# Key scores and exponentials over pairs of key blocks, a LayerNorm scaling moved to GpSimd, FFN weight loads spread over the steps, and the FFN's norm cut in three

## The chip, the cores and the metric

One Trainium2 chip, 8 cores, each with its own two sequences of the batch of 16 (data parallel, no traffic between the cores). The time is the device time of the slowest core in microseconds, the median of three runs for the kernel before.

## What is computed

One transformer layer, pre-norm, on `x` of [16, 2048, 1024] float32:

```
h = layernorm(x)                        # no weights
latent = h @ Wkvd                       # 256 wide
q = [h @ Wq | rope(h @ Wqr)]            # 16 heads, 64 + 32
k = [latent @ Wku | rope(h @ Wkr)]      # the rotated 32 are shared by all heads
v = latent @ Wvu
s = causal(q k^T / sqrt(96)); m = rowmax(s)
attn = exp(s - m) / (sum exp(s - m) + exp(lobo_log))
x = x + (attn v) @ Wo
g = layernorm(x)
x = x + bitlinear(silu(bitlinear(g, w_gate)) * bitlinear(g, w_up), w_down)
```

`bitlinear` rounds its input row to 8 bits by the row's largest magnitude, and its weight to -1, 0, 1 by the mean magnitude of the whole matrix. INNER is 4096.

## The kernel before, in words

**Stages.** Each core runs prologue(0), attention(0), prologue(1), attention(1), FFN, each between barriers. A prologue makes the transposed hidden states, latent, values, the rotated keys and the projections of the first pair of heads. An attention stage (`stage_attention`, L646) works through 8 pairs of heads of its sequence. The FFN (L1106 to L1381) goes over 32 tiles of 128 rows.

**The order of an attention stage is written out by hand.** All five engines run the same loop `for x in range(NSTEP)` (L697, L856, L960, L990, L1060), and each does at step x what is due there. Nothing but semaphores ties one engine's step to another's. A pair has 80 steps; `m_items` and `e_items` (L583 to L586) list its 80 blocks of row scores and its 80 blocks of key scores, by unit (Q, hd): a query block Q of 512 and one of the pair's two heads, with 4, 4, 8, 8, 12, 12, 16 and 16 blocks. Per step and stream:
- **lag 0, row scores** (L777): 128 queries by up to 512 keys into bank 0 or 1; VectorE takes the row maximum straight from the bank (`maximum`, L882). At a unit's end VectorE takes the minimum of the negated maxima (L896) and GpSimd splits it in three bf16 parts (`split`, L1039).
- **lag 6, transposed maxima** (L844): four 128x128 matmuls into bank 4; ScalarE copies them into the rows 96 to 127 of the queries (L1000), so that the next product has the maximum subtracted.
- **lag 18, projections of the next pair** (L812): ten steps for each half of 512 columns, keys into bank 4 (two matmuls, copied by ScalarE in `k_evict`, L242), queries into bank 5 (eight matmuls, read by VectorE in `q_times_table`, L220, finished by GpSimd in `q_evict`, L227).
- **lag 26, key scores and exponential** (L795, L980): 128 keys by up to 512 queries into bank 2 or 3, then one ScalarE Exp into one of 12 slots of `PT`. A step may not fill a bank until the exponential of two steps before has read it.
- **lag 31, product with the values** (L830): up to four matmuls of 65 columns into bank 6 or 7, by head; after a unit VectorE divides (`normalize`, L902) and SP stores.

Blocks on the diagonal are narrower (512, 384, 256 and 128 queries) and get a mask by a further matmul (L790, L806).

**Work put beside it.** Attention(0) takes sums of magnitudes of the FFN weights in 96 pieces (ScalarE Abs, L1020), and makes the hidden states of the second sequence: statistics (L926), one square root for each four rows (L1012, `next_root`), and scaling in halves of 512 on VectorE (`next_hidden`, L941), stored and loaded transposed later. Attention(1) rounds the same 96 pieces (GpSimd L1091, ScalarE L1027), SP stores them. Every load and store goes through SP's one queue, in the order of its loop. At step 615 of attention(1) SP issues `load_ffn_weights` (L632) in one go: `wosb` (2 MB) and eight loads of 1 MB.

**FFN.** For tile t TensorE runs gate and up products for Q = 0 to 3 (16 matmuls each into `psG` and `psU`, L1223), the output projection of tile t+1 between Q = 1 and Q = 2 (L1230, `psO`), and the down product of tile t-1 (64 matmuls, L1241). `psG` is free again after ScalarE's Silu (L1264), `psU` after VectorE's multiplication (L1324). VectorE does `product(t, 0)`, `product(t, 1)`, then all of `hidden(t + 1)` (residual, statistics, norm, largest magnitude, rounding: L1270 to L1316), `product(t, 2)`, `product(t, 3)`, `rounding(t)`, `output(t - 1)`. ScalarE's square root of tile t+1 (L1252) stands before the Silu of Q = 2.

## Time and profile before

| | us |
|---|---|
| three runs | 2935.34, 2939.36, 2939.74 |
| the profiled execution | 2940.29 |
| its span, first to last instruction, slowest core (6) | 2938.8 |
| attention(0) and attention(1) with its end | 632, 625 |
| FFN from its first gate product | 1490 |
| busy: TensorE, VectorE, ScalarE, GpSimd | 2584.1, 1816.3, 1277.8, 592.1 |

Busy time is an average over stages of different kinds; a stage is read by its own window and its own waits. A wait is booked on the waiting instruction with what released it. A TensorE instruction's busy time contains its latency, so a row of matmuls issued every 0.216 us shows 0.38 us each.

### The profile page before, as it was taken

The numbers are of one execution on the slowest core, as the hardware profiler recorded it, in microseconds if no ns is written. First come the engines' busy times: TensorE is split into PE (matmuls) and PEld (weight loads), VectorE is DVE, ScalarE is ACT, GpSimd is POOL, SyncE is SP. The second block draws the span as 40 slices with busy tenths as digits, with TensorE's granted clock in tenths as the row PEclk, the third lists the DMA queues.
The fourth block names the chain that finished last, engine by engine and source line by source line (L and its number), as shares of the span: only waits on it lengthen the run. The fifth ranks groups of instructions, "written<-read, shape, count | busy, mean of one in ns | idle before, by whom it ended". The sixth has DMA issues, their size and how long they took to land.

```text
span 2938.8 us, 56371 instructions; the slowest of 8 cores (2923.5 to 2938.8 us)
## 1 busy us (share of the span) xinstructions
PE 2584.1 (88%) x16367; PEld 1299.3 (44%) x16578; DVE 1816.3 (62%) x3292; ACT 1277.8 (43%) x2154; POOL 592.1 (20%) x1044
## 2 busy tenths in 40 slices
PE   3888888887888888885599999999999999999997
PEld 1354454454345555553244444444444444444443
DVE  5687887786377777876255455554555545555452
ACT  2588887788478888885211111111111111111110
POOL 4443333331355555552000000000000000000000
PEclk9899999999899999998799999999999999999998
DMA  9456454446044444447322222322223222232222
GB/s 240 113 145 158 118 156 111 140 134 145 30 130 130 132 130 131 132 119 210 106 58 58 51 61 52 67 58 51 61 51 68 58 51 61 51 67 60 51 48 50
DMA packets 395810, 282.22 MB, mean 96 GB/s; under 512 B 312064, under 2 KB 353152, under 8 KB 394624
## 3 DMA queue, kind: packets, MB, share of 16 engines
q1 hardware_dynamic: 395520, 278.60, 37.6%
q8 instruction: 151, 2.47, 0.4%
q14 instruction: 139, 1.14, 0.1%
HBM read 175.78 MB, written 44.04 MB: 75 GB/s over the span
## 4 chain that ended last, share of the span: by engine, by line
PE 38%; DVE 9%; issue 3%; ACT 1%; DMA 1%; DVEq 0%; ACTq 0%; SPq 0%
PE psD L1241 15%; PE psU L1223 11%; PE psG L1223 8%; PE psO L1200 4%; DVE fst L1278 1%; DVE gup L1324 1%; DVE x L1274 1%; DVE fmv L1291 1%; DVE h L1287 1%; DVE h L1303 1%; ACT L1252 0%; DMA gqT<-gupq 0%; ACT fmv L1252 0%; DVE fmv L1282 0%; DVEq L118 0%
## 5 line engine op out<-in xcount | busy, mean ns | idle before, releaser
L891 DVE TENSOR_REDUCE nmx<-S 128x1 f32<-128x512 f32 (+3 forms) x1280 | 751.0, 607 | 187.7 <-PE S L784 107.8
L985 ACT ACTIVATE PT<-S 128x512 bf16<-128x512 f32 (+3 forms) x1280 | 655.9, 531 | 199.5 <-PE S L800 80.8
L1264 ACT ACTIVATE gates<-psG,fg 128x1024 f32<-128x1024 f32 x128 | 142.6, 1114 | 929.5 <-PE psG L1223 929.1
L784 PE MATMUL S<-KT,QT 96*128 96x512 bf16 (+3 forms) x1280 | 454.1, 356 | 77.6 <-DVE nmx L891 63.6
L800 PE MATMUL S<-QT,KT 128*128 128x512 bf16 (+3 forms) x1168 | 405.3, 347 | 99.3 <-ACT PT L985 95.0
L1223 PE MATMUL psG<-w8g,xqT 128*128 128x512 fp8e4 x2048 | 464.2, 380 | 25.0 <-DMA xqT<-xq 13.7
L1223 PE MATMUL psU<-w8u,xqT 128*128 128x512 fp8e4 x2048 | 462.8, 379 | 14.0 <-DVE gup L1324 14.0
L1241 PE MATMUL psD<-w8d,gqT 128*128 128x512 fp8e4 x2048 | 449.6, 380 | 12.8 <-DMA gqT<-gupq 12.8
L1324 DVE TENSOR_TENSOR gup<-psU,gates 128x1024 f32<-128x1024 f32 x128 | 156.5, 1223 | 405.5 <-PE psU L1223 405.5
L208 PE MATMUL S<-w8g,w8u 128*128 128x512 bf16 x967 | 356.0, 384 | 21.7 <-ACT PT L985 8.8
L836 PEld LDWEIGHTS S<-V,PT 128*128 128x128 bf16 x4352 | 286.3, 98 | 193.9 <-issue 10.2
L836 PE MATMUL S<-V,PT 128*128 128x65 bf16 x4352 | 341.5, 194 | 10.0 <-ACT PT L985 1.9
L1223 PEld LDWEIGHTS psG<-w8g,xqT 128*128 128x128 bf16 x2048 | 198.4, 98 | 275.1 <-issue 41.7
L1223 PEld LDWEIGHTS psU<-w8u,xqT 128*128 128x128 bf16 x2048 | 198.1, 98 | 263.0 <-issue 28.8
L1241 PEld LDWEIGHTS psD<-w8d,gqT 128*128 128x128 bf16 x2048 | 201.0, 98 | 256.4 <-issue 16.5
L800 PEld LDWEIGHTS S<-QT,KT 128*128 128x128 bf16 x1280 | 125.1, 98 | 206.0 <-issue 165.3
L784 PEld LDWEIGHTS S<-KT,QT 96*128 96x128 bf16 x1280 | 125.1, 98 | 129.8 <-issue 113.0
L1252 ACT ACT_TABLE_LOAD x32 | 41.1, 1283 | 291.3 <-DVE fmv L1282 291.3
L238 POOL TENSOR_TENSOR QT<-qtmp,qswp 32x512 bf16<-32x512 f32 x128 | 161.3, 1260 | 18.9 <-POOL QT L236 6.0
L1327 DVE TENSOR_REDUCE mx<-gup 128x1 f32<-128x1024 f32 x128 | 156.1, 1220 | 13.9 <-DVE gup L1324 0.9
L233 POOL COPY qswp<-qtmp 32x512 f32<-32x512 f32 x128 | 78.0, 609 | 398.8 <-DVE qtmp L223 393.1
L208 PEld LDWEIGHTS S<-w8g,w8u 128*128 128x128 bf16 x1024 | 99.9, 98 | 77.8 <-issue 28.8
(101 smaller groups left out, 2399.6 us busy)
## 6 DMA issues: line engine op xcount, KB each, us to landing
wr<-wgT SPq DMA_DIRECT2D x64, 512.0 KB, 5.4
wr<-wuT SPq DMA_DIRECT2D x64, 512.0 KB, 4.7
wr<-wdT SPq DMA_DIRECT2D x64, 512.0 KB, 4.5
w8u<-wqp SPq DMA_DIRECT2D x16, 1024.0 KB, 7.6
fx<-x SPq DMA_DIRECT2D x32, 512.0 KB, 5.2
out<-osb SPq DMA_DIRECT2D x32, 512.0 KB, 5.3
w_scr<-w8o SPq DMA_DIRECT2D x96, 128.0 KB, 1.8
xb<-x SPq DMA_DIRECT2D x16, 512.0 KB, 6.4
```

Of the source, the lines that this page charges most:

```text
L208: return tensor.matmul(out=ps, lhsT=wqb[P % 2][:, a:a + 128], rhs=hT[:, T * k + 512 * c:T * k + 512 * (c + 1)], start=(k == 0), stop=(k == 7))
L238: gpsimd.tensor_tensor(q[64:96, cols], tq[64:96, :], qswp[64:96, :], ALU.add).then_inc(q_ev, 1)
L784: mm = tensor.matmul(out=bank(n % 2, w), lhsT=QT[P % 2][hd][0:96, 128 * i:128 * i + 128], rhs=KT[P % 2][hd][0:96, 512 * c:512 * c + w], st ...
L800: mm = tensor.matmul(out=bank(2 + n % 2, 512, off), lhsT=KT[P % 2][hd][:, 128 * j:128 * j + 128], rhs=QT[P % 2][hd][:, 512 * Q + off:512 * ...
L836: mm = tensor.matmul(out=S[:, 512 * (6 + hd) + 65 * t: 512 * (6 + hd) + 65 * t + 65], lhsT=pt(p, Q, hd, j, 128 * t, 128 * t + 128), rhs=V3 ...
L891: vector.tensor_reduce(out=nmx[U % 2][:, a:a + 1], in_=bank(n % 2, w), axis=AX.X, op=ALU.max, negate=True).then_inc(m_max, 1)
L985: scalar.activation(out=pt(p, Q, hd, j, off), in_=bank(2 + n % 2, 512, off), func=AF.Exp).then_inc(e_exp, 1)
L1223: mm = tensor.matmul(out=ps[:, 512 * n:512 * (n + 1)], lhsT=xqT[t % 2][:, 128 * k: 128 * k + 128], rhs=wsb[:, a:a + 512], start=(k == 0), ...
L1241: mm = tensor.matmul(out=psD[:, 512 * n:512 * (n + 1)], lhsT=gqT[:, 128 * k:128 * k + 128], rhs=w8d[:, a:a + 512], start=(k == 0), stop=(k ...
L1264: scalar.activation(out=gates[u % 2][:], in_=psG[:], func=AF.Silu, scale=fg[:, t:t + 1]).then_inc(f_gate, 1)
L1324: vector.tensor_tensor(gup[:, q4], psU[:], gates[u % 2][:], ALU.mult).then_inc(f_gup, 1)
L1327: vown.count(vector.tensor_reduce(out=mx[:, Q:Q + 1], in_=gup[:, q4], axis=AX.X, op=ALU.max, apply_absolute_value=True))
```

## The change

The key blocks are taken two at a time. Four banks (2 to 5) make two slots of 1024 columns, through which the key scores of two blocks and the transposed maxima pass in turn, under two counters (`slot_full`, `slot_free`) in place of six. One Exp reads both blocks; the diagonal's blocks lie side by side (512 + 384, 256 + 128). Projections of keys and queries share bank 6, in 20 steps for 512 columns of both heads; the two products share bank 7. The first four blocks' products of a unit are issued in one step. The scaling of the second sequence's hidden states is one GpSimd instruction a row tile. The FFN weight loads are issued at nine steps from 590 to 654. In the FFN the output projection stands behind Q = 0, and `hidden` is three functions between the products. Cut to its core:

```diff
-    NPT = 12
-    LE, LX, LP, LT = 26, 18, 31, 6
+    NPT = 6
+    LE, LX, LT = 26, 18, 6
+    def place(Q, j):
+        i = j - 4 * Q
+        if i < 0:
+            return 512 * (j % 2), 512, 0
+        return ((0, 512, 0), (512, 384, 128), (0, 256, 256),
+                (256, 128, 384))[i]
+            maxima_at[g + 1 + LT] = (g // 80, Q, hd)
+        double_at[2 * D + LE + 1] = D
+        if j < 4:
+            x = 2 * (D - j // 2) + LE + 7
+            products_at.setdefault(x, []).extend(
+                [(p, Q, hd, j), (p, Q, hd, j + 1)])
+        else:
+            x = 2 * D + LE + 4
+            products_at[x] = [(p, Q, hd, j)]
+            x += 1
+            products_at[x] = [(p, Q, hd, j + 1)]
+    q_steps = {5: (0, (0,)), 6: (0, (1,)), 7: (0, (2,)), 8: (0, (3,)),
+               9: (0, (4,)), 10: (0, (5,)), 11: (0, (6, 7)),
+               14: (1, (0,)), 15: (1, (1,)), 16: (1, (2,)), 17: (1, (3,)),
+               18: (1, (4, 5)), 19: (1, (6, 7))}
+    next_scale = {126 + 120 * b: b for b in range(4)}
+    next_whole = {129 + 120 * (i // 4) + 6 * (i % 4): i for i in range(NST)}
+    ffn_load = {590 + 12 * i: i for i in range(4)}
+    ffn_load.update({638 + 4 * i: 4 + i for i in range(5)})
-                    if s == 1 and x == NMAIN - 25:
-                        load_ffn_weights(sync)
+                    if s == 1 and x in ffn_load:
+                        load_ffn_weights(sync, ffn_load[x])
+                def key_scores(D):
+                    need(tensor, slot_free, r - 1)
+                    for j in (j0, j0 + 1):
+                        c0, w, off = place(Q, j)
+                        mm = tensor.matmul(out=slot(r, c0, c0 + w),
...
+                    mm.then_inc(slot_full, 1)
+                def project(P, c, step):
+                    if step == 2:
+                        tensor.wait_ge(q_tm, 8 * P + 2 * c)
...
+                            if hd == 0:
+                                tensor.wait_ge(k_ev, 8 * P + 2 * c + 2)
+                            else:
+                                tensor.wait_ge(q_tm, 8 * P + 2 * c + 1)
+                def exponential(D):
+                    if D >= NPT:
+                        scalar.wait_ge(p_done, NMAIN // 2 * s + D - NPT + 1)
+                    scalar.wait_ge(slot_full, r + 1)
+                    scalar.activation(
+                        out=PT[:, a:a + c0 + w], in_=slot(r, 0, c0 + w),
+                        func=AF.Exp).then_inc(slot_free, 1)
+                def next_hidden(i):      # on gpsimd
+                    gpsimd.wait_ge(n_mu, i // 4 + 1)
+                    gpsimd.tensor_scalar(
+                        out=hb[i % 2][:], in0=xb[i % 4][:],
+                        scalar1=nmu[:, i % 4:i % 4 + 1],
+                        scalar2=rs[:, i % 4:i % 4 + 1], op0=ALU.add,
+                        op1=ALU.mult).then_inc(n_h, 1)
-                        if Q == 1 and t + 1 < NTILE:
+                        if Q == 0 and t + 1 < NTILE:
                             project(t + 1)
                 product(t, 0)
+                if t + 1 < NTILE:
+                    residual(t + 1)
                 product(t, 1)
                 if t + 1 < NTILE:
-                    hidden(t + 1)
+                    normalized(t + 1)
                 product(t, 2)
+                if t + 1 < NTILE:
+                    quantized(t + 1)
                 product(t, 3)
```

`residual` ends with the variance (L1282), `normalized` with the factor of the rounding (L1300), `quantized` holds L1302 to L1316. ScalarE copies both heads' keys in one step (LX + 2).

## Rows read from the trace of the kernel before

**Rows 1.** Windows by stage: start:end length, then busy (x instructions) by engine, clock, DMA, GB/s.

```profile
108.00:740.00 632.00, 518.13 (x4643) 306.56 (x4728) 494.30 (x1036) 499.16 (x965) 218.48 (x451) 0.96 0.52 138
...
797.00:1374.00 577.00, 491.52 (x4491) 288.39 (x4574) 458.78 (x941) 468.73 (x826) 306.48 (x524) 0.99 0.46 134
1374.00:1402.00 28.00, 0.47 (x7) 0.27 (x5) 1.92 (x6) 1.53 (x3) 2.38 (x6) 0.55 0.88 267
1402.00:1422.00 20.00, 14.37 (x148) 10.15 (x150) 1.65 (x6) 15.36 (x30) 0.59 (x1) 0.87 0.09 22
...
1449.00:2924.00 1475.00, 1435.22 (x6563) 641.43 (x6593) 773.31 (x1137) 232.57 (x222) 0.00 (x0) 0.99 0.26 56
```

**Rows 2.** Waits in attention(0): us in total, times, longest.

```profile
DVE nmx L891 <- PE S L784: 54.7, 104, 3.9
...
PE S L784 <- DVE nmx L891: 35.5, 66, 1.7
PE S L800 <- ACT PT L985: 34.3, 51, 3.0
...
PE S L849 <- ACT KT L243: 7.2, 13, 0.7
```

**Rows 3.** Waits in attention(1) up to its last row scores.

```profile
PE S L800 <- ACT PT L985: 30.2, 59, 1.6
...
PE S L784 <- DVE nmx L891: 28.1, 52, 1.3
...
PE S L849 <- ACT KT L243: 8.6, 13, 0.7
```

**Rows 4.** ScalarE by shape: exponentials of attention(0), a cast of prologue(1).

```profile
L985 ACT ACTIVATE PT<-S 128x512 bf16<-128x512 f32 x448 | 258.6, 596 | 87.4 <-PE S L800 45.0 <-PE S L806 21.8 <-remote 4.5
...
L467 ACT CAST w8u<-S 128x1024 bf16<-128x1024 f32 x4 | 4.0, 1012 | 8.9 <-PE S L502 8.9
```

**Rows 5.** Scaling on VectorE in attention(0), and GpSimd's nearest instructions.

```profile
L948 DVE TENSOR_SCALAR nh<-nx,nmv,nrs 128x512 bf16<-128x512 f32 x32 | 19.9, 623 | 0.6 <-DVE nrs L944 0.5
...
L1091 POOL TENSOR_SCALAR wr<-wr,sw 128x1024 f32<-128x1024 f32 x94 | 105.4, 1122 | 10.4 <-POOL QT L238 10.2 <-POOL msp L1054 0.2
```

**Rows 6.** Four products in a row in attention(0), and a square root's stall.

```profile
453.71 0.28 PE L836 MATMUL S<-V,PT 128*128 128x65 bf16 x4
453.84 0.33 PE L784 MATMUL S<-KT,QT 96*128 96x384 bf16 x1
...
457.97 0.38 PE L800 MATMUL S<-QT,KT 128*128 128x512 bf16 x1 [3.01 <-ACT PT L985]
```

**Rows 7.** SP's queue at the weight loads, and GpSimd and TensorE behind it.

```profile
1382.69 3.84 SPq L639 DMA_DIRECT2D w8u<-w_scr  x1
...
1399.19 1.12 POOL L1091 TENSOR_SCALAR wr<-wr,sw 128x1024 f32<-128x1024 f32 x1 [33.81 <-DMA wr<-wdT]
...
1402.24 0.59 PE L800 MATMUL S<-QT,KT 128*128 128x512 bf16 x1 [27.77 <-ACT PT L985]
```

**Rows 8.** Chain through one FFN tile: start, us, what.

```profile
1976.24 13.81 PE psD L1241 x64
...
2022.18 13.81 PE psD L1241 x64
```

**Rows 9.** All engines in the same tile, in order of time: start, us.

```profile
2007.43 1.23 DVE L1274 TENSOR_TENSOR x<-psO,fx 128x1024 f32<-128x1024 f32 x1 [0.84 <-PE psO L1200]
...
2010.43 1.28 ACT L1252 ACT_TABLE_LOAD   x1 [8.75 <-DVE fmv L1282]
...
2014.59 3.61 PE L1223 MATMUL psG<-w8g,xqT 128*128 128x512 fp8e4 x16 [0.36 <-ACT gates L1264]
...
2016.60 0.69 DVE L1314 TENSOR_SCALAR xq<-h 128x1024 bf16<-128x1024 f32 x1 [0.18 <-DVE fu L1309]
...
2018.57 3.61 PE L1223 MATMUL psU<-w8u,xqT 128*128 128x512 fp8e4 x16 [0.36 <-DVE gup L1324]
...
2018.75 1.27 SPq L1143 DMA_TRANSPOSE aT<-a_scr  x1
```

More of the change, by code:

```diff
@@ L812, in project @@
-                def project(P, m, k, maxima):
-                    c, hd = divmod(m, 2)
-                    if m % 2 == 0 and k == 0:
-                        tensor.wait_ge(k_ev, 8 * P + m)
-                        need(tensor, m_row, maxima)
-                        for kk in range(2):
-                            mm = k_matmul(tensor, bank(4), P % NPAIR, c, kk)
-                        mm.then_inc(k_ps, 1)
-                    if k >= 2:
-                        if k == 2:
-                            tensor.wait_ge(wq_bf, P + 1)
-                            tensor.wait_ge(q_tm, 8 * P + m)
-                        mm = q_matmul(tensor, bank(5), P, hd, c, k - 2)
-                        if k == 9:
-                            mm.then_inc(q_ps, 1)
@@ new lines, in project @@
+                def project(P, c, step):
+                    if step == 2:
+                        tensor.wait_ge(q_tm, 8 * P + 2 * c)
+                        for k in range(2):
+                            mm = k_matmul(tensor, bank(6), P % NPAIR, c, k)
+                        mm.then_inc(k_ps, 1)
+                    elif step in q_steps:
+                        hd, ks = q_steps[step]
+                        if ks[0] == 0:
+                            tensor.wait_ge(wq_bf, P + 1)
+                            if hd == 0:
+                                tensor.wait_ge(k_ev, 8 * P + 2 * c + 2)
+                            else:
+                                tensor.wait_ge(q_tm, 8 * P + 2 * c + 1)
+                        for k in ks:
+                            mm = q_matmul(tensor, bank(6), P, hd, c, k)
+                        if ks[-1] == 7:
+                            mm.then_inc(q_ps, 1)
@@ L835, in product @@
+                def product(p, Q, hd, j):
+                    if j % 2 == 0:
+                        n = 80 * p + e_items.index((Q, hd, j))
+                        tensor.wait_ge(slot_free, NSLOT * s + 1
+                                       + slot_of_double[n // 2])
+                    if j == 0:
+                        need(tensor, o_sb, 8 * (NPAIR * s + p) + 2 * Q + hd)
                     for t in range(max(0, j - 4 * Q), 4):
                         mm = tensor.matmul(
-                            out=S[:, 512 * (6 + hd) + 65 * t:
-                                  512 * (6 + hd) + 65 * t + 65],
@@ L845, in transposed_maxima @@
+                def transposed_maxima(p, Q, hd):
+                    U = 8 * (NPAIR * s + p) + 2 * Q + hd
+                    r = NSLOT * s + slot_of_max[(p, Q, hd)]
                     tensor.wait_ge(m_split, U + 1)
-                    need(tensor, m_row, U)
-                    tensor.wait_ge(k_ev, keys)
+                    need(tensor, slot_free, r - 1)
                     for t in range(4):
                         mm = tensor.matmul(
-                            out=S[:, 2048 + 128 * t:2176 + 128 * t],
+                            out=slot(r, 128 * t, 128 * t + 128),
@@ L985, in exponential @@
                     scalar.activation(
-                        out=pt(p, Q, hd, j, off),
-                        in_=bank(2 + n % 2, 512, off),
-                        func=AF.Exp).then_inc(e_exp, 1)
+                        out=PT[:, a:a + c0 + w], in_=slot(r, 0, c0 + w),
+                        func=AF.Exp).then_inc(slot_free, 1)
                 for x in range(NSTEP):
-                    at = stream(x, LE)
-                    if at:
-                        exponential(NMAIN * s + x - LE, at[0],
-                                    *e_items[at[1]])
@@ L995, in _ @@
[L995 to L1008 removed]
+                    if x in double_at:
+                        exponential(double_at[x])
@@ new lines, in _ @@
+                    at = projected(x, LX)
+                    if at and at[2] == 2:
+                        P, c, _ = at
+                        scalar.wait_ge(k_ps, 4 * P + c + 1)
+                        for hd in range(2):
+                            k_evict(scalar, 6, P, hd, c)
+                    if x in maxima_at:
+                        p, Q, hd = maxima_at[x]
+                        r = NSLOT * s + slot_of_max[(p, Q, hd)]
+                        scalar.wait_ge(slot_full, r + 1)
+                        scalar.copy(
+                            out=QT[p % 2][hd][96:128, 512 * Q:512 * (Q + 1)],
+                            in_=S[96:128, 1024 * (1 + r % 2):
+                                  1024 * (1 + r % 2) + 512]).then_inc(
+                                      slot_free, 1)
@@ L1269, in _, with residual @@
         def _(vector):
-            def hidden(t):
+            def residual(t):
                 x2t = x2[t % 3]
```

254 lines of the change are left out of this document (128 added, 126 removed).

## The prediction, as it was put on record

> **What bounds the kernel now.** I read the windows by stage first, then the waits inside each attention stage, then the order of time where the stages meet, then the chain through one FFN tile. The windows [rows 1] show four different regimes. In both attention stages TensorE, VectorE and ScalarE are each busy 78 to 85% and none is full, so the stages are bound by how the three wait for each other, step by step; attention(0) takes 632 us and attention(1) 577 us up to its last row scores. Then come 28 us in which nothing computes (0.47 us of TensorE) while the DMA share is 0.88. Then the FFN, 1475 us at 1435 us of TensorE: TensorE's own time. The chain that ended last runs back through the FFN alone, so attention has to be read from its waits. There TensorE waits for ScalarE's exponentials and key copies for 34.3 + 7.2 = 41.5 us in attention(0) [rows 2] and 30.2 + 8.6 = 38.8 us in attention(1) [rows 3], and for VectorE's maxima for 35.5 and 28.1 us. VectorE in its turn waits 54.7 us for row scores in attention(0) [rows 2]: part of ScalarE's lateness reaches it through TensorE.
>
> The sum is made against the profiled execution, 2940.3 us (span 2938.8 and 1.5 around it); the median shown, 2939.4, lies 0.9 us lower, and I leave that aside. A measurement of this kernel can tell about 0.2% from no change, 6 us.
>
> **Exponentials over two blocks.** An exponential of 512 columns takes 596 ns; the nearest row that reads 1024 columns over two banks is a cast of 1012 ns [rows 4], which also excludes a penalty for the second bank. So one in place of two saves 2 x 0.596 - 1.012 = 0.18 us, on the diagonal as well, since what goes is the part of an instruction that does not grow with its columns. 640 instructions go: 640 x 0.18 = 115 us of ScalarE, 58 in each stage, of 499 and 469 busy [rows 1]. On the path this is worth only what TensorE waits for. How much goes: a step is 577 / 640 = 0.90 us [rows 1]. Before, a bank has to be read two steps after it is filled, room 1.8 - 0.6 = 1.2 us for whatever else ScalarE has in its queue. After, the product asks for the exponential three steps after the fill and the key scores four, room 2.7 - 1.0 = 1.7 us. The 0.5 us gained is as long as the mean stall, 30.2 / 59 = 0.51 us [rows 3], so I take three quarters of the waits as gone, with none and all as the ends. In attention(0) the four square roots with their table loads stay (3.01 us of stall at one [rows 6], 12 for four): (41.5 - 12) x 0.75 = 22 us. In attention(1) 38.8 x 0.75 = 29 us.
>
> **What the four banks cost.** The first four blocks' products now go out in one step, in the same step as a double key score: twelve matmuls more than usual, at 0.13 us for four [rows 6] 0.39 us, 64 times a stage; VectorE has one row buffered and loses part of that. The transposed maxima take a whole slot, so the key scores after them find one slot instead of two, and both key copies, of 512 columns each like an old exponential, come in one step. I price all this at a third of 0.39 us a unit, 64 x 0.13 = 8 us a stage; the ends are 0 and 64 x 0.39 = 25 us. Bank 7 for both heads costs nothing: VectorE divides four steps before the next unit's first product, and the row scores cannot run more than two steps ahead of VectorE; without that cover it would be the division of about 1 us. Bank 6 alone likewise: the queries of the second head wait for VectorE's read of three steps before. PT has six slots of two blocks, of which at most four wait for their products.
>
> **Scaling on GpSimd.** 32 instructions of 623 ns [rows 5], 19.9 us, leave VectorE in attention(0); four come that work on four columns only, so I count 19 us net. GpSimd takes 16 of about 1.12 us (its one-input instruction of the same size [rows 5]), 18 us on an engine busy 218 of 632 us [rows 1]. Behind them in its queue stand the splits of the maxima, needed five steps later, and the finished queries, needed tens of steps later, so they are covered; without the cover 16 x 1.12 us. VectorE is waited for about half of the places where TensorE waits: I take 10 of the 19, ends 0 and 19.
>
> **The clock.** In attention(0) the granted clock averages 0.96, in attention(1) 0.99 [rows 1]: stretches at 1.2 GHz instead of 2.4, one of them just behind the 3.01 us stall. 0.04 x 632 = 25 us of TensorE at full clock. With fewer stalls I give back a third, 8 us; ends 0 and 15.
>
> Attention(0): 22 + 10 + 8 - 8 = 32 us. Attention(1): 29 - 8 = 21 us.
>
> **Weight loads spread.** SP issues the nine loads in one go, one waiting for room behind the other, the last until 1382.69 + 3.84 = 1386.5 [rows 7]. In its queue behind them stands the next piece of `w_down`; GpSimd waits 33.8 us for it, ScalarE for GpSimd, and TensorE 27.8 us for ScalarE [rows 7]. With loads 12 steps (11 us) apart the pieces keep their lead of 13 steps. The demand is 134 GB/s [rows 1] plus 1 MB in 11 us, 95: 229, under the 267 GB/s moved in the jam [rows 1]. The last five loads come at 638 to 654, after the last piece is loaded; they need 5 MB at 267 GB/s, 20 us, and the stage has about as much left (20 us for its last 29 steps [rows 1]), so the last stores of attention and the FFN's first transposes find a short queue, at most one load of 3.8 us [rows 7]. Late next is the same chain as before from the barrier to the first gate product. Gain 27.8 - 3 = 25 us; ends 10 and 29.
>
> **FFN.** A tile takes 2022.18 - 1976.24 = 45.94 us [rows 8]. Its 208 matmuls at 13.81 / 64 = 0.2158 us take 44.88. The missing 1.06 us is at two places [rows 9]: the gate product of Q = 3 waits for a Silu that had to stand behind the square root, which waited 8.75 us for the variance, and two table loads of 1.28 us; the up product of Q = 3 waits for VectorE, still in `hidden`. After the change the output projection ends 6.9 us earlier, the variance is there before the Silu of Q = 1 is done, both table loads lie ahead of the gate product of Q = 2, and each third of `hidden`, which is 9.9 us in one piece from 2007.43 to 2017.29 [rows 9], fits between two up products 6.9 us apart beside `product`, two passes over 1024 columns like the residual's of 1.23 us [rows 9]. Both stalls go: 31 x 1.06 = 33 us; ends 25 and 33. In SP's queue the transposed rounded rows come a little later, and the load of the attention rows behind them, issued at 2018.75 [rows 9], is needed by the next tile's output projection: before, that starts at 2007.4 - 3.5 + 45.9 = 2049.8, 31 us on, after the change 24 us on.
>
> **Sum.** 32 + 21 + 25 + 33 = 111; 2940.3 - 111 = 2829 us.
>
> A rule that speaks against the first part is weighed here alone. The Trainium skill (Perfetto Trace Analysis, "Optimizing Scalar/DVE Operations") says that where Scalar or Vector are not saturated but cause bubbles on other engines, breaking instructions up may let work be done sooner; this change does the opposite at 79 to 81% busy. By that rule the attention stages would get slower; the trace decides between them by room, as above, and the result of the rule is the rival on the other side.
>
> **Rivals.**
> - **VectorE takes the place of ScalarE.** Its 35.5 and 28.1 us of being waited for grow as ScalarE's shrink, and its own work does not change in attention(1). For it: it is as busy as ScalarE. Against: it waits 54.7 us for row scores. Attention gives nothing: 2940 - 58 = 2882.
> - **All of it goes.** Every wait for ScalarE but the roots' (29.5 + 38.8), all 19 us of VectorE, 8 of clock, no price: 95. 2940 - 58 - 95 = 2787.
> - **The loads still collide.** 2 MB at step 590 push a piece late, or the last five delay the FFN's first transposes: the 25 us stay, 2854.
> - **The FFN's stall only moves** to the up product of Q = 1 or 2, by VectorE: 2829 + 33 = 2862. This is also the case in which that part does not do what it says.
> - **Slower: the shared slots.** At each of 128 units the transposed maxima hold one slot, and the key scores after them wait for a whole double exponential, 1.01 us, with none of ScalarE's time coming back: 129 us against the 58 outside attention, 2940 + 71 = 3011. It decides from 58 / 128 = 0.45 us a unit. Against it: the slot that the maxima take is asked for again only three steps later, and their copy is shorter than a double exponential.
>
> **How the numbers follow.** Forecast 0.50 (its own range 2805 to 2855), VectorE 0.16, all of it 0.17, loads 0.08, FFN 0.05, slower 0.04. The range takes in the first two rivals up to their far tails: 2778 to 2884. Faster than 2934 in every case but the last, less 0.01 for a mixture near nothing: 0.95, 0.01, 0.04.
>
> **What would show it.** Attention(0) near 600 us and attention(1) near 556 to its last row scores; TensorE's waits for Exp at a quarter, and ScalarE's double Exp near 1.01 us. If VectorE is the bound, the wait of row scores for maxima is well over 40 us in each stage. No wait over 5 us for the piece of `w_down`; SP's load issues short. FFN tiles of 44.9 us with no wait at gate and up products. The forecast is wrong if the waits for Exp stay above 20 us a stage, if a wait for the maxima's slot appears at each unit, or if a gap of over 10 us stays before the FFN.

## The result, and the profile after

The kernel after takes 2896.8 us (median of 4 runs) against 2937.4 for the kernel before beside it: ratio 0.987 [0.985, 0.989], 1.3% faster. I had forecast 2829 us and a range of 2778 to 2884: the side was right, the size was not, 41 us in place of 111. A run in which one die ran at a lower clock, 3013.2 us, plays no part in the ratio, and such runs are left out of all medians below. The profiled execution took 2897.4 us (span 2895.8), 42.9 less than the one of before.

Windows of the slowest core after, cut as the prediction cut them (start:end length, busy by engine, clock, DMA, GB/s):

```profile
111.00:709.00 598.00, 507.14 (x4573) 277.83 (x4574) 471.81 (x999) 448.79 (x628) 233.84 (x462) 0.97 0.55 144
...
788.00:1389.00 601.00, 504.96 (x4569) 278.21 (x4567) 451.91 (x941) 431.89 (x520) 304.53 (x522) 0.97 0.47 132
1389.00:1438.00 49.00, 17.20 (x174) 9.65 (x174) 10.74 (x26) 17.18 (x20) 1.89 (x5) 0.77 0.81 238
1438.00:2895.00 1457.00, 1438.75 (x6640) 650.74 (x6640) 774.60 (x1138) 232.62 (x222) 0.00 (x0) 0.99 0.27 57
```

Against [rows 1], ScalarE works 36.8 us less in attention(1) (431.9 for 468.7; the forecast had 58), and yet that stage is the one that became longer. The same four marks in every trace say where the time went. In the table each is the median over the 8 cores of one profiled execution, in us: attention from its first row scores to its last, the hand-over from there to the first gate product, the FFN from there to the end.

| kernel | attention(0) | attention(1) | hand-over | FFN |
|---|---|---|---|---|
| before | 603.5 | 574.5 | 72.9 | 1490.1 |
| after | 597.7 | 599.1 | 45.8 | 1457.7 |
| forecast gain | 32 | 21 | 25 | 33 |
| measured gain | 5.8 | -24.6 | 27.1 | 32.4 |

The two parts outside attention came as forecast. In the chain that ended last, one FFN tile now takes 1594.24 - 1549.35 = 44.89 us, its matmuls' own time, for 45.94 in [rows 8]:

```profile
1549.35 13.81 PE psD L1305 x64
...
1594.24 13.81 PE psD L1305 x64
```

In SP's queue `wosb` goes out at 1344.66 and the other eight loads from 1358.69 to 1398.85, between the stores of the rounded pieces, and the stalls of 33.81 and 27.77 us [rows 7] are gone; in the waits around the hand-over TensorE waits 3.1 us for Exponentials:

```profile
1358.69 0.58 SPq L687 DMA_DIRECT2D w8g<-w_scr  x1
...
1398.85 4.06 SPq L687 DMA_DIRECT2D w8u<-w_scr  x1
```

What is left of the hand-over are the FFN's first transposes (13.0 us for `aT`, 13.3 us for `xqT`).

The waits of attention(0) after, to be held against [rows 2] (engine, line, awaited: us in total, times, longest):

```profile
PE S L834 <- DVE nmx L941: 52.3, 116, 1.1
...
PE S L855 <- ACT PT L1034: 11.9, 19, 2.4
...
PE S L216 <- DVE qtmp L224: 9.1, 27, 0.8
...
PE S L209 <- DVE qtmp L224: 7.3, 23, 0.8
```

The waits for ScalarE did go. [rows 2] runs on past the last row scores; up to them TensorE's waits for Exponentials and key casts at these places were 31.1 and 7.2 us, and 11.9 and 0.3 are left, with 4.9 us more at the transposed maxima, which now wait for a slot. But TensorE waits 16.8 us longer for VectorE's maxima, and 16.4 us where the next projection asks for the one bank that VectorE still reads. Before, that wait had 5.5 us:

```profile
PE S L208 <- DVE qtmp L223: 5.5, 13, 0.9
```

Over all rows of this stretch TensorE's waits for ScalarE fall from 45.1 to 17.4 us and those for VectorE rise from 46.7 to 68.7. In attention(1), against [rows 3]:

```profile
DVE nmx L941 <- PE S L834: 75.7, 121, 2.8
...
PE S L834 <- DVE nmx L941: 57.0, 112, 4.5
...
ACT w8o L1074 <- POOL wr L1155: 26.5, 21, 1.9
PE S L855 <- ACT PT L1034: 24.0, 35, 1.8
...
PE S L216 <- DVE qtmp L224: 6.7, 27, 0.3
...
PE S L209 <- DVE qtmp L224: 6.0, 28, 0.2
```

Here the waits for Exponentials are still 24.0 us. Over all rows, those for ScalarE fall from 41.7 to 24.0 us and those for VectorE rise from 29.0 to 69.7: 23.0 us more waiting, in a stage that is 24.6 us longer. And there is a row that the prediction did not look at: ScalarE, which has time to spare, stands 26.5 us for GpSimd's rounding of the weight pieces. Before, it was

```profile
ACT w8o L1027 <- POOL wr L1091: 9.1, 14, 1.1
```

The order of time shows what that wait does after:

```profile
1018.06 1.12 POOL L1155 TENSOR_SCALAR wr<-wr,sw 128x1024 f32<-128x1024 f32 x1
...
1019.33 1.15 ACT L1074 ACTIVATE w8o<-wr,negmagic 128x1024 fp8e4<-128x1024 f32 x1 [1.57 <-POOL wr L1155]
...
1020.39 1.00 ACT L1034 ACTIVATE PT<-S 128x1024 bf16<-128x1024 f32 x1
...
1021.53 0.38 PE L855 MATMUL S<-QT,KT 128*128 128x512 bf16 x1 [1.60 <-ACT PT L1034]
```

Read it upwards: TensorE's key score waits 1.60 us for a slot; the Exponential that frees it began at 1020.39 because the Sign stood in front of it in ScalarE's queue; the Sign had waited 1.57 us for a rounding that began at 1018.06, behind GpSimd's split of the maxima.

The durations were right: the Exponential over two banks takes 1020 ns (forecast 1.01 us), GpSimd's scaling 1193 ns (forecast about 1.12).

```profile
L1034 ACT ACTIVATE PT<-S 128x1024 bf16<-128x1024 f32 x182 | 184.8, 1020 | 69.2 <-PE S L855 56.2 <-PE S L895 11.2
...
L1111 POOL TENSOR_SCALAR nh<-nx,nmu,nrs 128x1024 bf16<-128x1024 f32 x16 | 19.1, 1193 | 6.2 <-DMA h_scr<-nh 3.5 <-POOL QT L239 2.6
```

### The profile page after: what moved, and what is told of

The parts are those of the page before. It is cut to its first block, busy times and chain, and to the rows that moved or that the text cites. A ratio compares the mean times of both kernels' runs of the same rounds, so it can differ in the third digit from the quotient of the medians.

```text
span 2895.8 us, 53312 instructions; the slowest of 8 cores (2878.6 to 2895.8 us)
## 1 busy us (share of the span) xinstructions
PE 2589.1 (89%) x16578; PEld 1270.1 (44%) x16578; DVE 1788.9 (62%) x3264; ACT 1203.2 (42%) x1514; POOL 608.4 (21%) x1060
## 4 chain that ended last, share of the span: by engine, by line
PE 50%; DMA 1%; DVE 0%; issue 0%; ACT 0%; DVEq 0%; SPq 0%; ACTq 0%
PE psD L1305 15%; PE psG L1287 15%; PE psU L1287 15%; PE psO L1264 4%; DMA gqT<-gupq 0%; DMA xqT<-xq 0%; DMA aT<-a_scr 0%; DVE h L1372 0%; DVE xq L1383 0%; DVE fst L1342 0%; DVE osb L1433 0%; ACT L1316 0%; DVE gup L1393 0%; DVE x L1338 0%; DVE mx L1396 0%
## 5 line engine op out<-in xcount | busy, mean ns | idle before, releaser
L941 DVE TENSOR_REDUCE nmx<-S 128x1 f32<-128x512 f32 (+3 forms) x1280 | 739.7, 606 | 209.2 <-PE S L834 131.8
L1034 ACT ACTIVATE PT<-S 128x1024 bf16<-128x1024 f32 (+2 forms) x640 | 564.5, 894 | 214.4 <-PE S L855 101.4
L855 PE MATMUL S<-QT,KT 128*128 128x512 bf16 (+3 forms) x1280 | 355.6, 348 | 42.8 <-ACT PT L1034 40.4
L209 PE MATMUL S<-w8g,w8u 128*128 128x512 bf16 x1024 | 351.3, 385 | 13.8 <-DVE qtmp L224 13.3
L895 PEld LDWEIGHTS S<-V,PT 128*128 128x128 bf16 x4352 | 234.6, 98 | 134.0 <-issue 11.7
L895 PE MATMUL S<-V,PT 128*128 128x65 bf16 x4352 | 277.5, 194 | 4.0 <-ACT PT L1034 3.5
L855 PEld LDWEIGHTS S<-QT,KT 128*128 128x128 bf16 x1280 | 110.9, 97 | 127.3 <-issue 75.2
L209 PEld LDWEIGHTS S<-w8g,w8u 128*128 128x128 bf16 x1024 | 99.1, 98 | 97.7 <-issue 32.2
L1433 DVE SCALAR_TENSOR_TENSOR osb<-psD,fd,x 128x1024 f32<-128x1024 f32 x32 | 41.1, 1284 | 149.2 <-PE psD L1305 149.2
```

The source lines that it names most:

```text
L209: return tensor.matmul(out=ps, lhsT=wqb[P % 2][:, a:a + 128], rhs=hT[:, T * k + 512 * c:T * k + 512 * (c + 1)], start=(k == 0), stop=(k == 7))
L855: mm = tensor.matmul(out=slot(r, c0, c0 + w), lhsT=KT[P % 2][hd][:, 128 * j:128 * j + 128], rhs=QT[P % 2][hd][:, 512 * Q + off: 512 * (Q + ...
L895: mm = tensor.matmul(out=S[:, 3584 + 65 * t:3584 + 65 * t + 65], lhsT=pt(p, Q, hd, j, t), rhs=V3[:, H * j + 2 * p + hd, 0:65], start=(j == ...
L941: vector.tensor_reduce(out=nmx[U % 2][:, a:a + 1], in_=bank(n % 2, w), axis=AX.X, op=ALU.max, negate=True).then_inc(m_max, 1)
L1034: scalar.activation(out=PT[:, a:a + c0 + w], in_=slot(r, 0, c0 + w), func=AF.Exp).then_inc(slot_free, 1)
```

## The experiments

Kernel times below are medians, and waits are those of one core; the kernel before took 2937.6 to 2939.3 us beside them. "a0" and "a1" are attention(0) and attention(1) in the table's measure.

### First: which part brought what

**e1_ffn_loads** is the kernel before with the change's two parts outside attention alone: in `residual`, `normalized`, `quantized` (the split of `hidden`), and

```
-                    if s == 1 and x == NMAIN - 25:
+                    if s == 1 and x in ffn_load:
+                        load_ffn_weights(sync, ffn_load[x])
```

> The kernel before with the FFN's norm in parts and the spread weight loads alone; attention's steps untouched. Theory A (these two parts gain what was forecast, and attention gives it back): about 59 us less than before, 2878, faster than the whole change; FFN from its first gate product 1457 us instead of 1490, last row scores to first gate product 49 us instead of 75, both attention stages as before (604 and 575 us of row scores). Theory B (the parts are worth what the whole change is, 41 us, since the loads disturb attention(1)): attention(1) gets 10 us or more longer, total about 2896.

2879.7 us, ratio 0.978 [0.975, 0.982]: 59.6 us, forecast 58. Hand-over 46.6, FFN 1458.1, a1 574.6 as before. So these two parts alone beat the whole change by 16 us, and attention as changed is a loss.

**e2_gpsimd_scaling** is the kernel before with the scaling of the other batch's rows moved alone (`next_scales` on VectorE, `next_hidden` on GpSimd).

> The kernel before with the scaling of the second sequence's hidden states on GpSimd alone. Theory A (it relieves VectorE as forecast): attention(0) 10 us shorter, 594 us of row scores, the rest unchanged, total 2927. Theory B (VectorE is not what is waited for there): within 3 us of before. Theory C (GpSimd's queue makes the splits of the maxima late): attention(0) longer, waits of TensorE for the transposed maxima or of VectorE for the split above 10 us.

2930.0 us, ratio 0.997 [0.995, 0.998]; a0 595.1, 8.4 us less, a1 574.8. The forecast term was 10.

**e3_keys_one_a_step** is the change with the two blocks of a double key score issued in two steps where a slot allows it.

```
-                    if x in double_at:
-                        key_scores(double_at[x])
+                    for D, part in half_at.get(x, ()):
+                        key_scores(D, part)
```

> The changed kernel with the first of the two key score blocks issued one step earlier than the second, so that TensorE's steps are even again; the Exp still reads both. Theory A (attention(1) lost its 25 us because a step with two key blocks is too long for the two banks of row scores and the next too short): attention(1) 10 to 20 us shorter than the change's 600, attention(0) too, waits of row scores for maxima back from 57 to about 35 us in attention(1), total 2865 to 2880. Theory B (the loss is in the slots shared with the maxima and ScalarE's longer instruction): no shorter, since the slot is now asked for a step earlier; waits of key scores for Exp rise above 24 us.

2897.9 us, the change's own time within what can be told: my theory A fell. TensorE asks for the slot a step earlier and waits longer for it: its waits for Exponentials in a1 rose to 32.4 us, for 24.0 in the change (a0 601.5, a1 594.4).

**e4_products_spread** is the change with the first four blocks' products at most two a step.

```
-            x = 2 * (D - j // 2) + LE + 7
-            products_at.setdefault(x, []).extend(
-                [(p, Q, hd, j), (p, Q, hd, j + 1)])
+            x = 2 * (D - j // 2) + LE + 6 + j // 2
+            products_at.setdefault(x, []).append((p, Q, hd, j))
+            x += 1
+            products_at.setdefault(x, []).append((p, Q, hd, j + 1))
```

> The changed kernel with the products of a unit's first four blocks at most two a step, over three steps, instead of four in one. Theory A (the burst of sixteen matmuls starves VectorE): attention(1) about 8 us or more shorter than 600, total 2880 or less. Theory B (the burst is hidden): within 3 us of the change, 2897. Theory C (bank 7 alone makes the earlier products wait for the division): longer, with a wait of products for VectorE.

2872.6 us, ratio 0.976 [0.973, 0.979]: 24 us under the change. a0 590.2, a1 586.8, so 7.5 and 12.3 us: the burst of 16 small matmuls is a cost by itself (in a0 no Sign goes out). In a1 ScalarE's wait for GpSimd hardly moved:

```profile
ACT w8o L1075 <- POOL wr L1156: 23.2, 21, 1.9
PE S L856 <- ACT PT L1035: 17.3, 22, 1.8
```

### Second: the rest of the loss in attention(1)

**e5_projections_one_bank** is the kernel before with the change's projections alone.

```
-                            mm = k_matmul(tensor, bank(4), P % NPAIR, c, kk)
+                            mm = k_matmul(tensor, bank(5), P % NPAIR, c, k)
...
-                    if at and at[2] == 9:
-                        q_times_table(vector, bank(5), 8 * at[0] + at[1],
+                    if at and at[2] in (11, 19):
+                        q_times_table(vector, bank(5),
```

> The kernel before, with one part of the change alone: the projections of keys and queries go through one bank, at the steps that the change gives them, and the queries' evictions and ScalarE's two key evictions move with them. Theory A (the loss that remains once the products are spread comes from the slots that the maxima share with the Exponentials, and from ScalarE behind GpSimd): the one bank costs little, the kernel takes 2937 us within 4, and attention(1) 573 to 577 us. Theory B (the one bank for the projections is a cost of its own: TensorE stands until VectorE has taken the product out of it): each of the 64 chunks of a stage costs 0.1 us or more, attention(1) takes 581 to 590 us, and the kernel 2945 to 2960 us.

2952.7 us, ratio 1.006 [1.003, 1.008]: slower, in theory B's range. a1 580.6, 6.1 more, on all cores alike and just under that range; a0 611.6, 8.1 more, with cores from 607 to 618. But theory B's mechanism does not show. In a1 TensorE waits 38.0 us for Exponentials and no longer for key casts, where [rows 3] has 30.2 + 8.6, and on the core read it never waits for VectorE's read of the bank. What is longer is TensorE's busy time, 497.4 us for 491.6 on core 6, and a part of that can be the granted clock, 0.98 for 0.99. The edit also moves the steps of the projections and of the key casts, so what the bank alone costs stays open.

**e6_sign_later** is e4 with the Sign five steps behind the rounding.

```
-                    if s == 1 and x - 3 in piece_at:
-                        c = piece_at[x - 3]
+                    if s == 1 and x - 5 in piece_at:
+                        c = piece_at[x - 5]
```

> The change with the spread products, and ScalarE's Sign two steps later (five steps behind GpSimd's rounding instead of three), the store of the eight-bit weights two steps later too. Theory A (ScalarE, which issues in order, stands for GpSimd's rounding for 23 us of attention(1), and the Exponential behind it comes late): that wait falls below 8 us, attention(1) falls from 585 us by 5 to 12 us, and the kernel takes 2861 to 2868 us. Theory B (ScalarE has the time to spare now, and TensorE is late for another reason): the wait falls, but attention(1) stays within 2 us, and the kernel takes 2870 to 2875 us.

2865.2 us, ratio 0.975 [0.974, 0.977]; a1 574.8, 12.0 us less, a0 as it was: theory A. The wait for GpSimd is gone from ScalarE's rows, and attention(1) is back at the time of before, not under it. The store of the rounded weights moves by two steps with it, and the granted clock in a1 is 0.98 for the 0.97 of e4, so a part of the 12.0 us is clock.

```profile
PE S L835 <- DVE nmx L942: 46.3, 101, 1.2
PE S L856 <- ACT PT L1035: 12.8, 22, 1.4
```

**e7_no_maxima_in_slots** leaves the maxima's transposes and their copy out of e4.

```
-            maxima_at[g + 1 + LT] = (g // 80, Q, hd)
...
-                        tensor.wait_ge(slot_free, NSLOT * s + 1
-                                       + slot_of_max[(p, Q, hd)])
+                        tensor.wait_ge(m_split, 8 * P + 2 * Q + hd + 1)
```

> The change with the spread products, with the transposes of the row maxima and ScalarE's copy of them left out (the maxima are computed and split, the key scores of a unit wait for the split, but their row stays zero). It takes 128 turns out of the slots that the Exponentials use, and 512 small matmuls and 128 copies with them, by themselves about 0.3 us of TensorE a unit, so some 19 us a stage where nothing covers them. Theory A (the shared slots are what remains of the cost of the four banks): each stage falls by more than TensorE's own share of them, by 25 us or more, and the kernel takes under 2825 us. Theory B (the maxima's turns cost only the work in them): each stage falls by 8 to 20 us, and the kernel takes 2832 to 2857 us.

2850.0 us; a0 586.5, a1 566.0, so 3.7 and 20.8 us. The kernel's time is theory B's, but both stages lie outside its 8 to 20 us, and theory A's 25 is not reached. Without a control this could not be read further, hence e17 and e18.

**e8_without_attention_parts** joins e1 and e2: all of the change but its attention.

> The kernel before with all of the change but its rearranged attention: the spread loads, the FFN norm in parts and the scaling on GpSimd, while key scores, Exponentials, projections and products stay as they were. Theory A (the parts add up, and the four banks cost 17 us more than they bring): 2937 less 59 less 8, so 2870 us within 4, under the change's 2897 by 23 to 31 us. Theory B (the scaling on GpSimd gains only where ScalarE has room, so it adds nothing here): 2879 us within 3.

2873.7 us, ratio 0.979 [0.976, 0.983], theory A: the parts add up. The change's rearranged attention therefore costs 2896.2 - 2873.7 = 22 us.

**e9_sign_later_old_attention** is e8 with the Sign's edit of e6.

> The kernel before with the loads, the FFN norm and the scaling of the change, its attention as before, and ScalarE's Sign two steps later. It is the control for the Sign: does ScalarE's wait for GpSimd cost the old attention as well. Theory A (it costs only where one long Exponential stands behind it, so it belongs to the price of the Exponentials over two blocks): attention(1) stays at 575 us within 1.5, and the kernel takes 2871 to 2875 us. Theory B (the Sign was late for both): attention(1) falls by 4 us or more, and the kernel takes under 2869 us.

2895.5 us: neither theory. a1 rose by 22.7 us, to 597.7, from an edit that takes no work and no dependency away. ScalarE's order of time shows the Sign between the two key casts:

```profile
1065.60 0.57 ACT L244 CAST KT<-S 64x512 bf16<-64x512 f32 x1
1066.07 1.15 ACT L1029 ACTIVATE w8o<-wr,negmagic 128x1024 fp8e4<-128x1024 f32 x1
...
1067.51 0.58 ACT L244 CAST KT<-S 64x512 bf16<-64x512 f32 x1
```

and TensorE's wait at the transposed maxima, which ask for the second cast, is 22.4 us where [rows 3] has 8.6:

```profile
PE S L856 <- ACT KT L244: 22.4, 14, 1.8
```

Its waits for Exponentials rise too, to 37.0 us for the 31.2 of e8.

**e10_change_sign_later** is the change itself with the Sign's edit.

> The change whole, its products in bursts as it has them, with ScalarE's Sign two steps later. Theory A (burst and Sign add up, each of its own): attention(1) falls by 9 to 15 us from 602, and the kernel takes 2883 to 2888 us. Theory B (one of the two hides behind the other): attention(1) falls by less than 4 us, and the kernel takes over 2893 us.

2877.6 us, ratio 0.981 [0.978, 0.985]; a1 578.1, a0 598.8. More than either theory said: 21.0 us of attention(1), so the Sign's place is most of what that stage lost, and with it moved the burst costs 3.3 us there (e6) in place of 12.3. The two are not independent. That each makes a late Exponential later is one reading of it; no run tests that.

### Third: what took the place of the waits

**e11_maxima_over_half** is e6 with each maximum over half of its columns.

```
-                        out=nmx[U % 2][:, a:a + 1], in_=bank(n % 2, w),
+                        out=nmx[U % 2][:, a:a + 1], in_=bank(n % 2, w // 2),
```

> The change with spread products and the later Sign; each of VectorE's maxima reads half of its columns, so half of the scores have no part in the maximum. TensorE's work stays. Theory A (with the waits for Exponentials gone, TensorE waits for VectorE's maxima in their place, and that is why attention(1) stays at 575 us): VectorE is some 0.25 us shorter at each of 640 maxima, TensorE's wait for them falls from 46 us below 25, each stage falls by 12 us or more, and the kernel takes under 2843 us. Theory B (TensorE's order and the shared slots hold the pace): each stage falls by less than 6 us, and the kernel takes 2853 to 2866 us.

**e12_exponentials_over_half** is e6 with each Exponential over the first half of its columns.

```
-                        out=PT[:, a:a + c0 + w], in_=slot(r, 0, c0 + w),
+                        out=PT[:, a:a + (c0 + w) // 2],
+                        in_=slot(r, 0, (c0 + w) // 2),
```

> The change with spread products and the later Sign; each Exponential takes only the first half of its columns (the probabilities of the others are left as they are), which makes it some 0.4 us shorter. Theory A (ScalarE no longer holds the pace: VectorE and TensorE do): each stage falls by less than 5 us, and the kernel takes 2853 to 2867 us. Theory B (the slot that an Exponential gives back late still holds TensorE): each stage falls by 10 us or more, and the kernel takes under 2847 us.

**e13_old_attention_half_maxima** and **e14_old_attention_half_exponentials** make the same two cuts in e8.

> The loads, FFN norm and scaling of the change with the attention of before (e8), and VectorE's maxima over half of their columns, so half of the scores have no part in the maximum. Theory A (VectorE held the old attention too, so the waits for Exponentials that the change removed were cover for it): the kernel falls by 60 us or more from 2874, to under 2815 us, as far as the new attention did (74 us). Theory B (the old attention was held by its Exponentials as well, and VectorE took over only in the new one): it falls by less than 45 us, and stays over 2829 us.

> As e8, with each Exponential over the first half of its columns (the other probabilities are left as they are). It takes about 0.2 us from each of 1280 Exponentials. Theory A (VectorE held the old attention too): the kernel falls by less than 15 us, as the new one did (12 us), and stays over 2858 us. Theory B (the Exponentials held it, as I forecast): attention(0) and attention(1) fall by 20 us or more each, and the kernel takes under 2835 us.

| attention | whole | half maxima | half Exponentials |
|---|---|---|---|
| old: kernel | 2873.7 (e8) | 2823.0 (e13) | 2835.3 (e14) |
| old: a0, a1 | 597.0, 575.0 | 568.8, 554.0 | 578.3, 558.3 |
| new: kernel | 2865.2 (e6) | 2789.8 (e11) | 2853.3 (e12) |
| new: a0, a1 | 589.7, 574.8 | 546.0, 543.1 | 585.0, 570.7 |

The two kernels with half Exponentials also clear `PT` on VectorE at the start of each stage, ahead of its first maxima:

```profile
L933 DVE MEMSET PT<- x2: 5178/5178/5178, 106.4 to 768.0; 128x6144 bf16 x2
```

So up to 5.2 us a stage, 10 us of the kernel, have to be added to what that cut brings. As for size, halving takes about 134 us a stage from VectorE's busy time and about 105 us from ScalarE's.

Theory A held in e11. In e12 it held as measured, 4.7 and 4.1 us a stage; with the clearing taken off, 9.9 and 9.3 us lie between the two theories. In the old attention neither did as I had put it: it is held by both engines, 51 us by the maxima and 38 to 49 us by the Exponentials. The new one is held by the maxima, 75 us, and much less by the Exponentials, 12 to 22 us. In TensorE's waits in a1 the two new kernels look like this, e11 first:

```profile
PE S L835 <- DVE nmx L942: 23.6, 45, 1.0
PE S L856 <- ACT PT L1035: 15.4, 24, 1.7
```

and e12, where 5.7 of the 55.9 us are the wait behind the clearing. Against e6, 9.2 us of waits for Exponentials went and about 4 came back as waits for maxima:

```profile
PE S L835 <- DVE nmx L944: 55.9, 102, 5.7
...
PE S L856 <- ACT PT L1039: 3.6, 6, 0.8
```

**e15_sign_six_behind** is e6 with the Sign one more step behind.

> The change with spread products, and the Sign six steps behind GpSimd's rounding instead of five (e6). GpSimd is long done in both. Theory A (only the wait for GpSimd counted): attention(1) stays at 575 us within 2, and the kernel takes 2863 to 2870 us. Theory B (what counts is which instruction stands behind the Sign on ScalarE, as the old attention showed, which lost 22 us by the same move): attention(1) changes by 4 us or more.

2872.5 us; a1 584.5, 9.7 us more than e6: theory B. ScalarE has no wait for GpSimd in either; the Sign's neighbours on ScalarE differ, and the place of the store. It shows as waits for Exponentials, 17.5 + 4.7 us for 12.8:

```profile
PE S L856 <- ACT PT L1035: 17.5, 30, 2.1
...
PE S L896 <- ACT PT L1035: 4.7, 7, 0.7
```

So with the wait for GpSimd gone, one place gains 12.0 us on e4 and the other 2.3: that wait alone does not explain what the Sign costs.

**e16_oS_on_scalar** moves VectorE's multiplication by the reciprocals to ScalarE, nothing left out.

```
+                    for i in range(4):
+                        inst = scalar.activation(
+                            out=oS[U % 2][:, 64 * i:64 * i + 64],
+                            in_=S[:, 3584 + 65 * i:3584 + 65 * i + 64],
+                            func=AF.Copy,
+                            scale=den[U % 2][:, 4 + i:5 + i])
```

> The change with spread products and the later Sign, nothing left out: VectorE's multiplication of each unit's product by the reciprocals (64 a stage, 0.42 us each and some 0.1 us of wait) goes to ScalarE, in four instructions over 64 columns each, a step later. It takes some 34 us of a stage from VectorE and gives ScalarE some 60 to 70 us. Theory A (VectorE holds the pace): each stage falls by 10 us or more, and the kernel takes under 2848 us. Theory B (the one product bank is given back later, and ScalarE's Exponentials come late in its place): the kernel takes 2860 us or more.

2874.4 us, 9 more than e6; a0 589.4, a1 584.0: theory B for the bank. TensorE's wait for maxima halves, and that for Exponentials hardly moves (15.2 us for 12.8), but the only product bank is given back late:

```profile
PE S L896 <- ACT oS L1038: 24.8, 31, 1.9
PE S L835 <- DVE nmx L942: 23.7, 64, 0.8
```

VectorE was busy 453 of 575 us in e6: it holds the pace through how soon a row-score bank comes back, not by being full. The Trainium skill (Perfetto Trace Analysis, "Optimizing Scalar/DVE Operations") says that offloading some work to Scalar may make sense if DVE is saturated. Here it is at 79%, and the offload lost 9 us.

**e17_new_without_maxima_turns** and **e18_old_without_maxima_turns** leave the maxima's transposes and copies out of e6 and of e8.

> The change with spread products and the later Sign (e6, 2867 us), with the transposes of the row maxima and ScalarE's copy of them left out, as in e7. Theory A (sharing the slots has a price): the kernel falls by 12 us or more further than the old attention does by the same cut (e18), and attention(1) falls below 563 us. Theory B (the maxima's turns cost only their work): the two gains agree within 6 us, and attention(1) stays between 564 and 570 us.

> The kernel with the loads, FFN norm and scaling of the change and the attention of before (e8, 2874 us), with the transposes of the row maxima and ScalarE's copy of them left out. In the old attention they have a bank that they share with the key projections only. Theory A (sharing the Exponentials' slots has a price in the new one): the kernel falls by less than 14 us, to 2860 us or more. Theory B (the transposes cost their work, wherever they stand): it falls by as much as e17 against e6 within 6 us, some 14 to 24 us.

2844.3 and 2842.0 us. In a1 the new attention falls by 14.8 us, to 560.0, the old by 15.2, to 559.8: the same. In a0 the new one falls by 4.7, the old by 15.8, so the kernels gain 20.9 and 31.7 us. No theory held whole: a1 is under the 563 us of theory A, but the new attention gains less than the old one, not more, and the two gains are not within the 6 us of theory B. A price for sharing the slots would make the new one gain more, and it does so in neither stage. Why it gains less in a0 stays open.

## Why the prediction was wrong

**The parts outside attention, right.** Spread loads 27.1 us (forecast 25), FFN 32.4 (33), both again in e1. **Scaling on GpSimd, right**: 8.4 us (10) in e2.

**The step that failed is the exchange between "Exponentials over two blocks" and "What the four banks cost"**: 22 + 29 us of credit and 8 us a stage of price. The credit was too large because VectorE came due in place of ScalarE, and the price left out the Sign. Taken apart by the runs:

- *Do the waits go?* Most of them in attention(0), where 17.4 us of waits for ScalarE are left of 45.1. In attention(1) 24.0 us stay in the change itself, above the 20 that I had named as a sign of being wrong; only with spread products and later Sign are they 12.8. The 41.5 us that I started from also left out rows of the same kind, 6.3 us for Exponentials and 5.5 us for VectorE's read of the bank, both where the query projections start.
- *Is a wait that goes worth its length?* Not in this change; this was the error of method. I had the rival, "VectorE takes the place", at 0.16, and set its sign: well over 40 us of waiting for maxima in each stage. It is 52.3 and 57.0 us after, and 46.3 in e6. Before, TensorE's stalls for ScalarE and for VectorE lay side by side in one loop of 640 steps; [rows 2] and [rows 3] show both. Even halved Exponentials, which take nearly three times as much from ScalarE's busy time as the change does in attention(1), bring the old attention 18.7 and 16.7 us (e14), with the clearing taken off at most 24 and 22.
- *The burst* of products was priced at 8 us a stage with the maxima's slots and key casts. By itself it costs 7.5 and 12.3 us (e4), the projections through one bank and at their new steps 8.1 and 6.1 (e5), of which I had the bank at nothing; for the maxima's slots no price shows (e17, e18). So about 16 and 18 us in place of 8 and 8, inside my upper end of 25, but with the place in part wrong: I had feared the shared slots, the slower rival, and trusted bank 6.
- *The Sign* was in no term. ScalarE's wait for GpSimd was in the trace of before at 9.1 us, and I moved three queues past each other (Exponentials, key casts, projections' evictions) without asking which instruction would stand behind the Sign. Its place costs 21.0 us of attention(1) in the change (e10), and is most of why that stage is slower where the other is not. How much of this is the wait for GpSimd and how much its neighbours is not told apart (e15).

For attention(1): forecast 29 - 8 = 21 us of gain, measured 24.6 us of loss. Sign and burst together are 24.3 of it (after against e6), the projections 6.1. If the parts add, the credit was 24.3 + 6.1 - 24.6 = 5.8 us in place of 29. In attention(0) the forecast had 22 of credit, 10 of scaling, 8 of clock and 8 of price, 32 us; measured are 5.8 of gain, 8.4 of scaling, 7.5 of burst and 8.1 of projections. By the same sum credit and clock together were 13.0 us in place of 30. That VectorE took the rest is shown by e11, e12 and the waits as a direction; its size to the microsecond is not, since the parts do not add.

**The clock term** (8 us in attention(0)) did not show: the granted clock is 0.97 in both attention windows after, for 0.96 and 0.99 [rows 1]. In attention(1) it went the other way: 0.03 x 601 - 0.01 x 577 = 12 us of full clock lost, an estimate from these rounded figures, for more time at 1.2 GHz instead of 2.4. Some of what Sign and burst cost there is this; no run separates it.

**The rule weighed against the trace.** The Trainium skill (Perfetto Trace Analysis, "Optimizing Scalar/DVE Operations") says that breaking up instructions may let work be completed sooner where Scalar or Vector are not saturated but cause bubbles on other engines. By it attention would have got slower, and attention(1) did. But the joined Exponentials were not what did it: with them still joined, e6 has attention(0) at 589.7 and attention(1) at 574.8, 7.3 under and level with e8. By this case the length of the instruction mattered less than what stood in front of it. The same page of the Trainium skill ("Optimization Strategy") says of a gap that repeats for a stretch of the kernel, on the engine that should be saturated, that it "can mean there isn't enough SBUF/PSUM for the next tile to be allocated". The waits for `qtmp` at L216 and L209, 16.4 and 12.7 us after for 5.5 and none before, look like that gap. But the old attention with one bank for the projections has none in attention(1) either (e5), so the bank alone does not make it.

The version that beats both kernels is e6, at 2865.2 us: 31 us under the change and 8 under e8. Of this, 7.3 us lie in attention(0), where no Sign goes out; in attention(1) the two are level, each at the best of the places tried for its Sign. So the rearranged attention pays, a little, once burst and Sign are out of its way; that the joined Exponentials alone do is not shown. More banks for the row scores, which would ease VectorE's hold directly, were not tried: all eight are in use.

## What to carry to other kernels

When three engines pass work round a loop and none is full, do not book a removed wait at its length: ask which other wait in the same steps then comes due, and measure it by shortening each engine's instruction in turn, in the old kernel, before building the new one (here 51 us for VectorE and 38 to 49 for ScalarE). When the order of an engine's queue changes, list for every instruction that waits on a third engine what now stands behind it. And when one part of a change is placed at a step, spread what it bundles: the four blocks' products in one step cost 24 us of kernel time (12 with the Sign moved), and a few lines gave it back.

## What I had not expected of the hardware

The phase of one instruction of 1.14 us in ScalarE's queue, of which 96 go out in a stage of 640 steps, moves that stage by 10 to 23 us with no work or dependency changed (the store of its result moves along): 3, 5 and 6 steps behind the rounding give 586.8, 574.8 and 584.5 us in the new attention (e4, e6, e15), 3 and 5 steps 575.0 and 597.7 us in the old one (e8, e9). Of the places tried, the best in one arrangement was the worst in the other.
